# The place numbers of a pick's comparison moved from SBUF to PSUM, the comparison placed ahead of the messages in layer 0

## The chip, the cores and the metric

One core of one Trainium2 chip runs the whole kernel. The metric is the device time of one execution in microseconds, the median of three runs.

## What is computed

Two layers of a graph network over 12,500 nodes of 48 features and 200,000 edges that are sorted by destination:

```
# layer 0
tmp = concat([x[dst], x[src], edge_attr_32], axis=1)        # 48 + 48 + 32 = 128
h   = relu(tmp @ W1 + b1)                                    # 128
msg = h @ W2 + b2                                            # 48
x   = layernorm(x + segment_sum(msg, dst, N))
# layer 1
m   = relu(x[src] + edge_attr_48)
x   = layernorm(x + (1 + eps) * x + segment_sum(m, dst, N))
```

## The kernel before

The edges are cut into 391 groups of 512 (four tiles of 128). As the edges are sorted by destination, the destinations of a group lie in a window of 48 nodes. Per group the kernel needs the source's features of 512 edges. It gets them in two ways.

Most tiles are gathered by GpSimd with an indirect DMA (`gather`, L542): 128 rows at a time out of DRAM, the row numbers read from `src_all`, which lies in SBUF inside `resid_sb`. The rows land in `edge`, a ring of 8 groups, so GpSimd can be at most 8 groups ahead: in layer 0 it waits for the transposes of group g - 8 (`trans`), in layer 1 for the addition of group g - 8 (`sum`, L1070).

The last tile of most groups is a "pick" (126 picks in layer 0, 306 in layer 1): it is computed on TensorE as a one-hot product. `find_places` (L1037, VectorE) compares a row of 128 place numbers, `place_row`, loaded by SyncE and broadcast over 125 partitions, with `places_sb`, a constant of 125 x 10 numbers, and writes ten one-hot matrices of 125 x 128 to `at_place`. `pick_rows` (L830, TensorE) multiplies each with the node features `x1_parts`, in two parts: 20 matmuls of 480 columns per pick, accumulated in one PSUM bank (`ps_early` in layer 0; `ps_h` and `ps_t`, four banks in turn, in layer 1). `select_rows` (L1046 and L1051, VectorE) chooses one of ten columns and writes the rows to `edge`.

Layer 0 goes by pairs of groups. In step p TensorE does: transposes of pair p (L758), the window product (L777), the sums of the messages of pair p - 3 (L732), which wait for `msg`, the output layer of pair p - 2 (L740, into `ps_m`), the hidden layer of pair p - 1 (L791), and the products of a pick or half a pick (L830). VectorE in step p: the selection of a pick that is ready, the windows' copies (L989), the accumulation of pair p - 3 (L971), the one-hots of pair p + 1 (L957, compared with `iota_sb` in SBUF), `offset_messages(p - 2)`, which waits for the output layer and adds b2 to `ps_m` of two groups (L974) and signals `msg`, and then, in three of four steps, the comparison of a later pick (L1037). ScalarE copies the transposes and does the relu of the hidden layer.

Layer 1 goes by groups. VectorE: the addition of gathered rows and edge features (L1070), the one-hots of the next group (L957, here compared with `ps_iota`, a copy of the same numbers in PSUM), every second group two accumulations (L971), then selection and comparison of picks as a plan says. ScalarE does the relu (L660). TensorE: every second group the sums of two groups (L732), and in every group 7 or 8 of the ten chunks of a pick, 14 or 16 matmuls of L830.

Each engine takes its work in the order written; between engines there are semaphores. PSUM has 8 banks. `ps_m` is one of them, 128 partitions by 2 x 4 x 48 numbers; its first 48 columns are `ps_iota` in layer 1, when the output layer is over.

Of the kernel before, what the change touches and what calls it, by code (L numbers as in the profile page):

```python
# [37 lines left out]
ALU = mybir.AluOpType  # L38
# [4 lines left out]
D = 48  # L43
# [3 lines left out]
P = 128  # L47
TILES = 4
GE = P * TILES
UNROLL = 4  # L50
WIN = 48
# [6 lines left out]
CHUNKS = 10  # L58
CN = N // CHUNKS
CB = 10  # L60
NP = CN // CB
# [43 lines left out]
def plan_pairs(first, last):  # L105


    picks, units = [], {}
    for s in range(first, last - 2, 4):
        for begin, end in ((s, s), (s + 1, s + 1), (s + 2, s + 3)):  # L110
            q, each = len(picks), CHUNKS // (end - begin + 1)
            for step in range(begin, end + 1):
                units[step] = [(q, (step - begin) * each + c) for c in range(each)]
            picks.append((2 * (end + 2) + 1, begin - 1, end + 1))
    return picks, units
# [3 lines left out]
PLAN0, PRODUCTS0 = plan_pairs(FIRST_PICK, LAST_PICK)  # L119
# [9 lines left out]
def build(nc, x, xT, src_tiles, dst_tiles, dst_groups, e32, e48, w1, w2, b1, b2, eps, ident, iota, center, normed,  # L129
          src_rows, src_columns, places, earlier, spare, out):  # L130
    ctx = ExitStack()
    with ctx:
        def sb(name, shape, dt=F32):
            return ctx.enter_context(nc.sbuf_tensor(name, shape, dt))

        def pb(name, shape, dt=F32):
            return ctx.enter_context(nc.psum_tensor(name, shape, dt))
# [48 lines left out]
        places_sb = sb("places_sb", [NP, CHUNKS])  # L186
# [38 lines left out]
        ps_as = pb("ps_as", [P, H + WIN])  # L225
        ps_a = [ps_as[0:WIN, 0:H], ps_as[TALL:TALL + WIN, 0:H]]
        ps_s = [ps_as[0:D, H:H + WIN], ps_as[TALL:TALL + D, H:H + WIN]]
        ps_m = pb("ps_m", [P, 2, TILES, D])
        ps_iota = ps_m[:, 0, 0, 0:WIN]
        ps_nodes = pb("ps_nodes", [P, GE])  # L230
        ps_early = pb("ps_early", [P, CB * D])[:, :]
        ps_picked = [ps[:, 0:CB * D] for ps in (*ps_h, *ps_t)]
# [39 lines left out]
        def layer_sems(n):  # L272
            per_slot = {"edges": RING // 2, "window": UNROLL, "rows": RING, "row": PLACED}
            counts = ("onehot", "awin", "stat", "trans", "edgeT", "pre", "h", "msgp", "sum", "msg", "seg", "acc",
                      "parts", "zeroed", "places", "ten", "picked", "staged", "nodes",
                      "resid", "square", "var", "std", "rstd", "norm")
            return {**{w: sems(f"s{n}_{w}", k) for w, k in per_slot.items()}, **{w: sem(f"s{n}_{w}") for w in counts}}
# [6 lines left out]
        S0, S1 = layer_sems(0), layer_sems(1)  # L284
# [40 lines left out]
        def pair(p):  # L325
            return [g for g in (2 * p, 2 * p + 1) if p >= 0 and g < GROUPS]

        def wait_for(eng, s, g):

            if g >= 0:  # L330
                eng.wait_ge(s, g + 1)
# [22 lines left out]
        def turns(q):  # L354

            return q // PLACED + 1
# [543 lines left out]
        def _(dve):  # L900
            def linked(s):

                count = [0]

                def link(ins):
                    count[0] += 1
                    ins.then_inc(s, 1)
                    dve.wait_ge(s, count[0])
                return link

            link = linked(s_prologue)
# [24 lines left out]
            link(nc.vector.tensor_tensor(rel[:, :, :], dst_t.rearrange("p (g t) -> p g t", t=TILES),  # L936
                                         ps_t[0][:, 0:SLOTS].unsqueeze(2).to_broadcast([P, SLOTS, TILES]), ALU.subtract))
            dve.wait_ge(s_const, 16 * N_CONST)
            link(nc.vector.tensor_scalar(res_scale[:, :], res_scale[:, :], 2.0, None, ALU.add))
            def list_places(step):  # L940

                places = col_place[:, 0:SLOTS]
                src_col = src_all.rearrange("p (g t) -> p g t", t=TILES)[:, :, TILES - 1]
                if step == 0:
                    dve.wait_ge(s_first_src, 16)
                    dve.wait_ge(s_src, 16)
                    link(nc.vector.tensor_scalar(places, src_col, 1.0 / CB, 0.5 / CB - 0.5, ALU.mult, ALU.add))
                elif step == 1:
                    link(nc.vector.tensor_scalar(places, places, ROUND, None, ALU.add))
                elif step == 2:  # L950
                    link(nc.vector.tensor_scalar(col_rest[:, :], places, -ROUND, -float(CB), ALU.add, ALU.mult))
                else:
                    nc.vector.tensor_tensor(col_rest[:, :], col_rest[:, :], src_col, ALU.add).then_inc(s_listed, 1)
# [22 lines left out]

            def offset_messages(p):

                if pair(p):
                    wait_for(dve, S0["msgp"], pair(p)[-1])  # L980
                for g in pair(p):
                    add_b2(S0["msg"], g % UNROLL)

# [12 lines left out]
            def steps0(p):  # L996


                for q, (_, _, select) in enumerate(PLAN0):
                    if select == p:  # L1000
                        select_rows(S0, PLAN0, q, [ps_early])
                if p == 3:
                    dve.wait_ge(s_xT, 16 * CHUNKS)
                if pair(p - 3):
                    wait_for(dve, S0["seg"], pair(p - 3)[-1])
                if pair(p):
                    place_windows(p)
                for g in pair(p - 3):
                    accumulate(S0, g)
                if 2 * LISTED <= p < 2 * LISTED + 2:  # L1010
                    for step in range(2):
                        list_places(2 * (p - 2 * LISTED) + step)
                for g in pair(p + 1):
                    onehots(S0, g, iota_sb[:, :])
                if piece_at(p, 6) is not None:
                    divide(S0, piece_at(p, 6), in_psum(piece_at(p, 6)), feats)
                offset_messages(p - 2)
                for q, (_, find, _) in enumerate(PLAN0):
                    if find == p:
                        find_places(S0, q)  # L1020
                if SPLIT_X <= p < SPLIT_X + PIECES // 2:
                    dve.wait_ge(s_rows_x, 16 * CHUNKS)
                    for h in range(2):
                        split((p - SPLIT_X, h), 0)
                c = piece_at(p, 4)
                if c is not None and c[1] == 1:
                    zero_sums(S0["staged"], c[0])
                if piece_at(p, 5) is not None:
                    sum_squares(S0, piece_at(p, 5))
                for m in range(2 * EARLY):  # L1030
                    if p == (2 * ITERS + 1 if m == 2 * EARLY - 1 else max(SPLIT_X1 + m // 3, 2 * (NORM_ITER + m) + 6)):
                        split(divmod(m, 2), PIECES)

            def find_places(S, q):

                dve.wait_ge(S["row"][q % PLACED], 16 * turns(q))
                nc.vector.tensor_tensor(at_place[:, q % PLACED, :, :], place_row[:, q % PLACED, :].unsqueeze(1).to_broadcast([NP, CHUNKS, P]),  # L1037
                                        places_sb[:, :].unsqueeze(2).to_broadcast([NP, CHUNKS, P]), ALU.is_equal).then_inc(S["places"], 1)

            def select_rows(S, picks, q, banks):  # L1040

# [247 lines left out]
```

## Time and profile before

| | us |
|---|---|
| median of 3 runs | 4539.13 (4514.07 to 4543.89) |
| the profiled execution | 4549.85, span 4548.1 |
| layer 0's gathers | 3.9 to 2398.5 |
| layer 1's gathers | 2458.8 to 4496.4 |

The rows of the profile name an engine, a line of the kernel, an operation and what it writes and reads. "Busy" is the time in which an engine works on instructions; "idle before" the time just before them in which it had none, with what ended it. PEclk is the granted clock of TensorE, 1.00 being 2.4 GHz and 0.50 being 1.2 GHz. "issue" is idle time that the profile can't put down to a wait. Matmuls overlap each other, so that their busy time is no measure of their rate; the rate is the number of them (x) in a stretch.

### The profile page before, as it was taken

What the parts mean: (1) busy time and instruction counts of PE and PEld (TensorE: products, weight loads), DVE (VectorE), ACT (ScalarE), POOL (GpSimd) and SP (SyncE); (2) the same over time, 40 slices, a digit from 0 to 9 for tenths busy, and PEclk for the clock granted to TensorE, in tenths of its full rate; (3) what the DMA queues carried; (4) which work ended last, traced back from release to release, by engine and by line L of the source; (5) the groups of instructions that cost most, each with busy time, mean ns of one, the idle gap of its engine ahead of it and who ended that gap; (6) DMA issues with size and microseconds to landing.
All of it is one profiled execution on the core that took longest, in us unless ns stands there. A gap on an engine that the chain in (4) does not pass through costs nothing.

```text
span 4548.1 us, 56486 instructions
## 1 busy us (share of the span) xinstructions
PE 3887.7 (85%) x21170; PEld 3024.4 (66%) x21170; DVE 2132.0 (47%) x4283; ACT 662.7 (15%) x1275; POOL 2835.2 (62%) x2700
## 2 busy tenths in 40 slices
PE   4679889999889889889979798788888897888888
PEld 2457667676667666667757576666777675666677
DVE  1233333333333333333325576556667575665555
ACT  1121212221212222122221000000000000001111
POOL 6666656665656656655553776667667676666563
PEclk8678878887878888888877898888889898988787
DMA  4122211221211222222211222122222122222221
GB/s 97 30 32 33 33 29 31 33 34 31 31 30 31 33 33 32 33 30 33 36 30 35 41 48 45 40 41 48 44 45 47 39 50 42 44 44 45 45 48 39
DMA packets 407402, 178.33 MB, mean 39 GB/s; under 512 B 279172, under 2 KB 406290, under 8 KB 407026
## 3 DMA queue, kind: packets, MB, share of 16 engines
q0 software_dynamic: 86272, 66.43, 10.5%
q1 hardware_dynamic: 318738, 107.75, 10.4%
q8 instruction: 170, 2.79, 0.3%
q14 instruction: 108, 0.88, 0.1%
q10 hardware_dynamic: 2114, 0.49, 0.1%
HBM read 169.43 MB, written 5.00 MB: 38 GB/s over the span
## 4 chain that ended last, share of the span: by engine, by line
PE 66%; another core or an unknown queue 15%; issue 11%; DVE 7%; POOL 0%; DMA 0%; ACT 0%; DVEq 0%; SPq 0%; POOLq 0%
PE ps_h L830 12%; PE ps_t L830 12%; PE ps_early L830 12%; PE ps_m L740 8%; PE ps_h L791 8%; PE ps_as L732 6%; PE ps_t L758 4%; DVE picked L1046 2%; PE ps_as L777 2%; PE ps_nodes L840 2%; DVE at_place L1037 1%; DVE edge L957 1%; DVE acc L971 1%; DVE pre L1070 1%
## 5 line engine op out<-in xcount | busy, mean ns | idle before, releaser
L542 POOL DMA_INDIRECT edge<-x,resid_sb x1438 | 1442.6, 1003 | 956.4 <-PE ps_t L758 470.7
L542 POOL DMA_INDIRECT edge<-x_dram,resid_sb x1258 | 1392.4, 1107 | 705.5 <-issue 374.2
L830 PE MATMUL ps_h<-x_parts,at_place 125*128 125x480 f32 x3080 | 782.9, 405 | 84.3 <-issue 77.6
L830 PE MATMUL ps_early<-x_parts,at_place 125*128 125x480 f32 x2520 | 735.2, 436 | 105.8 <-issue 76.0
L830 PE MATMUL ps_t<-x_parts,at_place 125*128 125x480 f32 x3040 | 779.9, 408 | 50.9 <-issue 49.6
L830 PEld LDWEIGHTS ps_h<-x_parts,at_place 125*128 125x128 f32 x3080 | 612.8, 202 | 215.2 <-issue 111.9
L830 PEld LDWEIGHTS ps_t<-x_parts,at_place 125*128 125x128 f32 x3040 | 603.3, 202 | 182.1 <-issue 83.5
L830 PEld LDWEIGHTS ps_early<-x_parts,at_place 125*128 125x128 f32 x2520 | 508.7, 204 | 323.5 <-issue 221.7
L1037 DVE TENSOR_TENSOR at_place<-place_row,places_sb 125x1280 fp32r<-125x1280 f32 x432 | 640.7, 1483 | 1.7 <-DMA place_row<-rows_dram 0.8
L732 PE MATMUL ps_as<-edge,msg 128*48 128x48 f32 x6256 | 381.9, 224 | 203.9 <-issue 148.2
L732 PEld LDWEIGHTS ps_as<-edge,msg 128*48 128x48 f32 x6256 | 309.6, 135 | 320.6 <-issue 241.3
L791 PE MATMUL ps_h<-edgeT,w_edge 128*128 128x512 f32 x782 | 513.6, 788 | 8.0 <-issue 7.7
L740 PE MATMUL ps_m<-w_sb,hT 128*128 128x48 f32 x3128 | 487.0, 317 | 22.6 <-issue 18.2
L989 DVE COPY w_edge<-ps_as 48x128 f32<-48x128 f32 x391 | 112.3, 287 | 795.9 <-remote 551.0
L740 PEld LDWEIGHTS ps_m<-w_sb,hT 128*128 128x128 f32 x3128 | 458.5, 231 | 38.4 <-issue 22.0
L971 DVE TENSOR_TENSOR acc<-acc,ps_as 48x48 f32 x782 | 157.2, 201 | 670.8 <-remote 466.5
L645 ACT ACTIVATE hT<-ps_h,b_sb 128x512 f32<-128x512 f32 x391 | 258.9, 686 | 1357.1 <-remote 843.6
L660 ACT ACTIVATE msg<-pre 128x192 f32<-128x192 f32 x391 | 142.8, 365 | 1679.9 <-DVE pre L1070 1269.6
L758 PE MATMUL ps_t<-ident_sb,edge 128*128 128x128 f32 x1564 | 253.9, 309 | 129.9 <-issue 96.4
L974 DVE TENSOR_TENSOR msg<-ps_m,b_sb 128x192 f32<-128x192 f32 x391 | 121.7, 353 | 475.9 <-remote 429.5
L758 PEld LDWEIGHTS ps_t<-ident_sb,edge 128*128 128x128 f32 x1564 | 215.6, 160 | 182.8 <-issue 128.5
L1051 DVE TENSOR_REDUCE edge<-picked 128x48 f32<-128x480 f32 x432 | 282.1, 653 | 14.9
(63 smaller groups left out, 1778.1 us busy)
## 6 DMA issues: line engine op xcount, KB each, us to landing
e_sb<-e SPq DMA_DIRECT2D x196, 192.0 KB
place_row<-rows_dram SPq DMA_DIRECT2D x432, 62.5 KB
edge<-e SPq DMA_DIRECT2D x196, 128.0 KB
edge<-x,resid_sb POOLq DMA_INDIRECT x1438
edge<-x_dram,resid_sb POOLq DMA_INDIRECT x1258
x_win<-xT SPq DMA_DIRECT2D x391, 9.0 KB
acc<-xT SPq DMA_DIRECT2D x10, 234.4 KB
feats<-x SPq DMA_DIRECT2D x10, 234.4 KB
```

The source lines that it names most:

```text
L542: pool.indirect_dma_start(out=cols, out_offset=None, in_=rows_of, in_offset=bass.IndirectOffsetOnAxis(ap=index, axis=0)).then_inc(done, 16)
L645: nc.scalar.activation(hT[:, g % 2, :], ps_h[g % 2][:, :], ACT.Relu, bias=b1_sb[:, :]).then_inc(S0["h"], 1)
L660: nc.scalar.activation(msg[:, u, :, :], pre1[:, u, :, :], ACT.Relu).then_inc(S1["msg"], 1)
L732: last = nc.tensor.matmul(ps_s[g % 2], lhsT=msg[:, g % UNROLL, t, :], rhs=edge[:, g % RING, t, 0:WIN], start=(t == 0), stop=(t == TILES - 1))
L740: last = nc.tensor.matmul(ps_m[:, g % 2, t, :], lhsT=hT[:, g % 2, t * P:(t + 1) * P], rhs=w2_sb[:, :], start=True, stop=True)
L758: last = nc.tensor.transpose(ps_t[g % 2][:, t * P:(t + 1) * P], edge[:, g % RING, t, :], ident_sb[:, :])
L791: nc.tensor.matmul(ps_h[g % 2][:, :], lhsT=w_edge[:, g % UNROLL, :], rhs=edgeT[:, g % UNROLL, :], start=True, stop=True).then_inc(S0["pre" ...
L830: last = nc.tensor.matmul(banks[q % len(banks)], lhsT=at_place[:, q % PLACED, c, :], rhs=x1_parts[:, c, part, :], start=(c == 0 and part = ...
L971: nc.vector.tensor_tensor(acc[0:D, bass.ds(first, WIN)], acc[0:D, bass.ds(first, WIN)], ps_s[g % 2], ALU.add).then_inc(S["acc"], 1)
L974: nc.vector.tensor_tensor(msg[:, slot, :, :], ps_m[:, slot % 2, :, :], b2_sb[:, :].unsqueeze(1).to_broadcast([P, TILES, D]), ALU.add).then ...
L1037: nc.vector.tensor_tensor(at_place[:, q % PLACED, :, :], place_row[:, q % PLACED, :].unsqueeze(1).to_broadcast([NP, CHUNKS, P]), places_sb ...
L1051: nc.vector.tensor_reduce(edge[:, group % RING, TILES - 1, D:2 * D], picked[:, :, :], AX.X, ALU.add).then_inc(S["picked"], 1)
```

## The change

The bank `ps_m` is widened by ten columns and named `ps_out`. The new columns, on 125 partitions, are `ps_places`; VectorE copies `places_sb` there once, before the layers. `find_places` compares with `ps_places` in place of `places_sb`, in both layers. In layer 0 the comparison reads the bank that TensorE's output layer writes, so it is moved to where TensorE can't be writing: into `offset_messages`, behind the wait for the output layer and ahead of the additions of b2. The step in which it stands is the same (`offset_messages(p - 2)` of step p takes the picks with `find == p`). The additions of b2, and the signal `msg` with them, then come behind it.

```diff
-        ps_m = pb("ps_m", [P, 2, TILES, D])
-        ps_iota = ps_m[:, 0, 0, 0:WIN]
+        ps_out = pb("ps_out", [P, 2 * TILES * D + CHUNKS])
+        ps_m = ps_out[:, 0:2 * TILES * D].rearrange("p (g t f) -> p g t f", g=2, t=TILES)
+        ps_iota = ps_out[:, 0:WIN]
+        ps_places = ps_out[0:NP, 2 * TILES * D:]
...
             dve.wait_ge(s_const, 16 * N_CONST)
+            link(nc.vector.tensor_copy(ps_places, places_sb[:, :]))
...
                 if pair(p):
                     wait_for(dve, S0["msgp"], pair(p)[-1])
+                for q, (_, find, _) in enumerate(PLAN0):
+                    if find == p + 2:
+                        find_places(S0, q)
                 for g in pair(p):
                     add_b2(S0["msg"], g % UNROLL)
...
                 offset_messages(p - 2)
-                for q, (_, find, _) in enumerate(PLAN0):
-                    if find == p:
-                        find_places(S0, q)
...
-                                        places_sb[:, :].unsqueeze(2).to_broadcast([NP, CHUNKS, P]), ALU.is_equal).then_inc(S["places"], 1)
+                                        ps_places.unsqueeze(2).to_broadcast([NP, CHUNKS, P]), ALU.is_equal).then_inc(S["places"], 1)
```

## Rows read from the trace of the kernel before

**Rows 1.** The page: busy time of the engines

```profile
PE 3887.7 (85%) x21170; PEld 3024.4 (66%) x21170; DVE 2132.0 (47%) x4283; ACT 662.7 (15%) x1275; POOL 2835.2 (62%) x2700
```

**Rows 2.** The page: the chain that ended last, shares by engine

```profile
PE 66%; another core or an unknown queue 15%; issue 11%; DVE 7%; POOL 0%; DMA 0%; ACT 0%; DVEq 0%; SPq 0%; POOLq 0%
```

**Rows 3.** Single lines: count, duration in ns (min/median/max), first and last start

```profile
L1037 DVE TENSOR_TENSOR at_place<-place_row,places_sb x432: 1480/1482/1541, 281.7 to 4515.1; 125x1280 fp32r<-125x1280 f32 x144
...
L542 POOL DMA_INDIRECT edge<-x,resid_sb x1438: 942/947/2182, 3.9 to 2398.5; - x180
L542 POOL DMA_INDIRECT edge<-x_dram,resid_sb x1258: 942/947/2258, 2458.8 to 4496.4; - x180
```

**Rows 4.** Timelines of POOL and DVE: start us, duration us, instruction

```profile
3036.67 0.94 POOL L542 DMA_INDIRECT edge<-x_dram,resid_sb  x1 [8.15 <-DVE pre L1070]
3037.92 2.14 POOL L542 DMA_INDIRECT edge<-x_dram,resid_sb  x1 [0.30 <-issue]
...
3037.18 0.65 DVE L1051 TENSOR_REDUCE edge<-picked 128x48 f32<-128x480 f32 x1
3037.75 1.48 DVE L1037 TENSOR_TENSOR at_place<-place_row,places_sb 125x1280 fp32r<-125x1280 f32 x1
```

**Rows 5.** Gathers by layer (280 to 2400, 2459 to 4500): busy, mean ns, idle

```profile
L542 POOL DMA_INDIRECT edge<-x,resid_sb x1256 | 1267.8, 1009 | 853.3 <-PE ps_t L758 438.2 <-issue 347.3 <-remote 67.7
...
L542 POOL DMA_INDIRECT edge<-x_dram,resid_sb x1258 | 1392.4, 1107 | 705.5 <-issue 374.2 <-DVE pre L1070 272.0 <-DMA x_dram<-feats 59.3
```

**Rows 6.** Waits of layer 1: us in total, times, longest

```profile
POOL edge L542 <- DVE pre L1070: 272.0, 66, 10.0
...
DVE pre L1070 <- DMA edge<-x_dram,resid_sb: 4.2, 3, 2.2
```

**Rows 7.** L830 alone by stretches: window, length, PE and PEld busy (count), clock, DMA

```profile
2924.00:2944.00 20.00, 18.08 (x81) 14.65 (x80) 1.00 0.27 62
2945.00:2957.70 12.70, 7.80 (x23) 4.44 (x23) 0.82 0.12 20
...
3016.00:3028.00 12.00, 6.24 (x12) 3.43 (x13) 0.59 0.13 19
...
3054.00:3064.00 10.00, 6.56 (x24) 3.84 (x22) 1.00 0.14 23
```

**Rows 8.** Timelines of POOL and PE at the ends of two slow stretches

```profile
3027.57 0.95 POOL L542 DMA_INDIRECT edge<-x_dram,resid_sb  x1 [0.30 <-issue]
...
3031.64 5.35 PE L830 MATMUL ps_t<-x_parts,at_place 125*128 125x480 f32 x16
...
3063.09 0.94 POOL L542 DMA_INDIRECT edge<-x_dram,resid_sb  x1 [0.30 <-issue]
...
3066.26 2.76 PE L830 MATMUL ps_t<-x_parts,at_place 125*128 125x480 f32 x6 [0.33 <-issue]
```

**Rows 9.** The one-hots, L957: duration in ns (min/median/max), layer 0 and layer 1

```profile
L957 DVE TENSOR_TENSOR edge<-iota_sb,rel x391: 343/347/359, 19.8 to 2420.8; 128x192 f32<-128x192 f32 x196
L957 DVE TENSOR_TENSOR edge<-ps_m,rel x391: 343/352/360, 2447.1 to 4527.5; 128x192 f32<-128x192 f32 x196
```

**Rows 10.** Waits of layer 0 (280 to 2400): us in total, times, longest

```profile
POOL edge L542 <- PE ps_t L758: 438.2, 105, 10.0
...
PE ps_as L732 <- DVE msg L974: 7.9, 5, 3.9
```

**Rows 11.** Timeline of a pair step of layer 0

```profile
1114.81 5.86 PE L830 MATMUL ps_early<-x_parts,at_place 125*128 125x480 f32 x20
1115.34 0.62 DVE L974 TENSOR_TENSOR msg<-ps_m,b_sb 128x192 f32<-128x192 f32 x2 [4.78 <-remote]
1115.88 1.48 DVE L1037 TENSOR_TENSOR at_place<-place_row,places_sb 125x1280 fp32r<-125x1280 f32 x1
...
1121.89 0.78 PE L732 MATMUL ps_as<-edge,msg 128*48 128x48 f32 x16
```

**Rows 12.** L1037's engine, idle before it (us, times)

```profile
  DMA place_row<-rows_dram: 0.8, 2
```

## The prediction

> **What bounds the kernel now.** I read the page first: TensorE is busy in 85% of the span, GpSimd in 62% [rows 1]. Then the chain that ended last: 66% of it lies on TensorE, 26% on "issue" and "unknown queue", only 7% on VectorE and nothing on POOL or a DMA [rows 2]. By that page the change, which touches one comparison on VectorE and through it GpSimd, should be worth nothing. So the question is what stands in those 26%.
>
> The comparison (L1037, `at_place`) takes 1480 to 1541 ns, median 1482: nothing ever holds it up. The gathers of GpSimd (L542) have a median of 947 ns in both layers, but maxima of 2182 and 2258 [rows 3]. The timeline shows when: a gather that began at 3037.92, 0.17 us after the comparison began at 3037.75, took 2.14 us, 1.19 more than its neighbour at 3036.67 which met none [rows 4]. Both inputs of the comparison (`place_row`, `places_sb`) are in SBUF, and the gather reads its indices from SBUF. So I read this as a lock that VectorE holds and the gather waits for. Grouped by layer: 1256 gathers took 1267.8 us in layer 0 and 1258 took 1392.4 us in layer 1 [rows 5]. At 947 ns each they would take 1189.4 and 1191.3, so 78 and 201 us are stall.
>
> Is the stall on the path? Directly, no. In layer 1 GpSimd itself waits 272.0 us (66 times) for L1070, because it may run only 8 groups ahead, and L1070 waits 4.2 us in the whole layer for a gather [rows 6]. Indirectly, I think yes, and this is what decides. L830 goes at two speeds. From 2924 to 2944 there were 81 matmuls in 20 us, 0.247 us each. From 2945.0 to 2957.7 there were 23 in 12.7 us, from 3016 to 3028 12 in 12 us, from 3054 to 3064 24 in 10 us, in the last of these at a granted clock of 1.00 [rows 7]. In these stretches TensorE waits for nothing that the profile shows ("issue"), VectorE waits for TensorE, and GpSimd goes on gathering every 1.25 us. They end when GpSimd stops: the last gather of one run is over at 3028.52 and from 3031.64 on sixteen matmuls follow each other with no gap; the next run's last is over at 3064.03, and six follow from 3066.26 [rows 8]. Counted in the timeline, layer 1 has some 35 slow stretches, 6 to 20 us long, and nearly all end 1 to 3 us after the last gather of a run. So while TensorE crawls it is GpSimd's remaining backlog that sets how long.
>
> How large is this? At full rate layer 1's 306 picks of 20 matmuls take 6120 x 0.247 = 1512 us; the sums (L732) add at most 0.78 us per pair of groups [rows 11], 152 us. That is 1664 of layer 1's 2038 us (2458.8 to 4496.4 [rows 3]); 374 are left for crawling, the slower clock behind it and real waits. A gather follows the last after 1.25 us [rows 4], so GpSimd free of stalls needs 1258 x 1.25 = 1572 us, with them 1773. TensorE at full rate (1664 / 391 groups = 4.26 us) is thus faster than GpSimd with stalls (4.53) and slower than GpSimd without (4.02). Now each fast stretch builds a backlog; without stalls it would build none.
>
> **The change part by part.**
> - *One input of L1037 in PSUM.* The duration: the same kind of operation with its numbers in SBUF takes 347 ns (layer 0's L957) and with them in PSUM 352 ns (layer 1's) [rows 9]. 5 ns x 432 comparisons = 2 us of VectorE; bounds 0 and, if the cost grew with elements (1280 against 192), 33 ns x 432 = 14 us. VectorE is off the path, I take 2. The Trainium skill ("Perfetto Trace Analysis", Optimizing Scalar/DVE Operations) speaks against the change here: about 60 ns of access overhead on SBUF, 125 on PSUM. By it the price would be an estimated 65 ns x 432 = 28 us; the trace shows 5 ns for L957, and I go by the trace.
> - *The lock goes.* With one SBUF input I expect gathers at 947 ns beside the comparison, as they are beside layer 1's L957, which has one SBUF input. Of the 78 us in layer 0, L957 (391 times 347 ns, still two SBUF inputs) keeps a share. The chance of being hit and the wait both grow with duration: 126 x 1.48² = 276 against 391 x 0.347² = 47, so 85%, say 60 us, goes; in layer 1 nearly all of the 201.
> - *How much of that is time.* Bounds: nothing (if crawling ends by itself) and 261 us (all). In layer 1 a run of gathers between two waits holds 201/66 = 3.0 us of stall, in long ones over 6, and the crawl at its end is 10 to 16 us: long enough to be shortened by all of it. But some runs end without a crawl, and there GpSimd only waits longer. I take two thirds: 134 us. In layer 0 GpSimd waits 438.2 us (105 times) for the transposes [rows 10], runs are short, and I take a third: 20 us.
> - *The comparison ahead of the messages in layer 0.* 126 times the two additions of L974 start 1.48 us later, and behind them the sums of the next step on TensorE, with everything queued behind those: output layer, hidden layer, products. Slack as it is now: the additions end at 1115.96, the first sum that wants them is at 1121.89, 5.9 us later, because the matmuls of L791 and twenty of L830 (1114.81 on, 5.86 us), then the transposes, come first [rows 11]. With ten products at full clock it is near 3 us. Only where VectorE is late already is it short: TensorE waits for L974 5 times, 7.9 us in all [rows 10]. I take 5 such waits plus a few near ones, 8 us; bounds 0 and 126 x 1.48 = 187. The comparison also waits for its row (L1037 waited 0.8 us for DMA in all [rows 12]), now ahead of the messages: nothing. The products get their comparison 0.6 us earlier: nothing, they start later anyway. `places` is copied to PSUM once: under 1 us.
>
> Sum: 4549.85 (the profiled execution) - 134 - 20 + 8 + 2 = 4406. That execution lies 11 us above the median of the runs, 4539.13, so against the median 4395.
>
> **The rivals.**
> - *TensorE crawls for reasons of its own.* If a slow stretch has a length of its own and GpSimd merely runs out of work in it, the stalls are hidden as the chain says (POOL 0% [rows 2]) and only the 10 us of costs remain: 4540 to 4550. For it: the onsets don't coincide with anything I can name. Against it: the crawls' ends so close behind the gathers'.
> - *The lock stays.* The comparison still has one SBUF input and writes SBUF. If the gathers waited for that: 4539 + 10 = 4549. Against it: the gather of 3036.67 took its 0.94 us although the reduction L1051, which reads one tensor of SBUF and writes SBUF, began in it at 3037.18 [rows 4], and the medians of 947 ns hold beside all the other work of VectorE. The Trainium skill ("SBUF — State Buffer", Who interferes with whom) sets the lock by two SBUF inputs against an engine that reads SBUF, but adds as an inference that descriptor generation needs the write side and so isn't held by such an operation. By that inference the change would free nothing; the 2.14 us gather contradicts it.
> - *The messages come too late (the other side).* In layer 0 the additions are 1.48 us later in 126 steps. It decides if more than two thirds of the steps had no slack: 187 - 20 = +167 at worst, break-even against layer 1's 134 at 104 steps; were layer 1's gain nil as in the first rival, 45 steps cost over 1%: 4600. Against it the 5.9 us above.
> - *Denser gathers make it crawl oftener (the other side too).* It crawls only while gathers flow. 35 crawls of 12 us; half as many again cost 17 x 9 = 150 us and eat the gain: 4560. Layer 0, whose gathers are nearly unstalled already, loses no more per gather, which speaks against.
>
> **How the numbers follow.** Forecast 0.64 (its own range 4310 to 4480), TensorE on its own 0.20, lock stays 0.05, messages late 0.05, denser gathers 0.06. The low end: all 261 us less 30 for costs and shorter crawls; the high end takes in the two cases of no change: 4310 to 4550. About 1% (45 us) is what a measurement of this kernel can tell from no change. Faster by more: 0.64 less 0.02 for a small gain, 0.62. Slower: half of the last two and the tail, 0.09. The same: 0.29.
>
> **What would show it.** L1037 still near 1.49 us; the gathers of layer 1 at a mean near 950 ns and a maximum near 1.0 to 1.3 us; in layer 0 what is left of the stall at L957. GpSimd's wait for L1070 per time up, its runs shorter; fewer or shorter stretches of "issue" on L830. In layer 0 TensorE's wait for L974 under 20 us. The forecast is wrong if the gathers are freed and layer 1 still takes 2040 us: then the crawl isn't GpSimd's.

## The result: slower by 3%

| | before | after |
|---|---|---|
| median, us | 4539.3 (4514 to 4556) | 4674.8 (4650 to 4719) |
| ratio | | 1.031, 95% interval 1.027 to 1.035 |
| the profiled execution's span | 4548.1 | 4709.9 |
| gathers of layer 0 | 3.9 to 2398.5 | 3.9 to 2432.8 |
| gathers of layer 1 | 2458.8 to 4496.4 (2038) | 2489.9 to 4662.5 (2173) |

Of the 162 us between the profiled executions 135 lie in layer 1 and 34 in layer 0, less a few at the ends. The profiled execution after lies 37 us above the median of its runs, the one before 11 us. The page after, first the busy times, then the chain that ended last, then two groups of instructions:

```profile
PE 3971.5 (84%) x21170; PEld 3040.0 (65%) x21170; DVE 2125.0 (45%) x4284; ACT 670.1 (14%) x1275; POOL 2579.7 (55%) x2700
...
PE 56%; another core or an unknown queue 21%; issue 12%; DVE 11%; DVEq 0%; ACT 0%; DMA 0%; SPq 0%
...
L544 POOL DMA_INDIRECT edge<-x,resid_sb x1438 | 1381.8, 961 | 1051.5 <-PE ps_t L760 547.7
L544 POOL DMA_INDIRECT edge<-x_dram,resid_sb x1258 | 1197.7, 952 | 1032.0 <-DVE pre L1074 589.7
```

The lines have moved by a few: the gather is L544 now, the products L832, the sums L734, the comparison L1041. The comparison and the gathers alone (count, min/median/max in ns, first and last start in us):

```profile
L1041 DVE TENSOR_TENSOR at_place<-place_row,ps_out x432: 1474/1478/1491, 280.1 to 4678.5; 125x1280 fp32r<-125x1280 f32 x144
...
L544 POOL DMA_INDIRECT edge<-x,resid_sb x1438: 942/947/1577, 3.9 to 2432.8; - x180
L544 POOL DMA_INDIRECT edge<-x_dram,resid_sb x1258: 941/947/1332, 2489.9 to 4662.5; - x180
```

So the change did what it was made for: the gathers of layer 1 lost 195 of their 201 us of stall (1197.7 against 1392.4 in [rows 5]), their maximum fell from 2258 to 1332 ns [rows 3], and the comparison is no dearer (median 1478 ns against 1482). GpSimd has 256 us less to do. It waits it all away: 589.7 us for L1074 against 272.0 [rows 6], and the kernel is slower.

The waits of layer 1 (us in total, times, longest), before (2459 to 4500), then after (2480 to 4700), show who pays:

```profile
DVE acc L971 <- remote: 466.5, 104, 26.7
...
PE ps_as L732 <- issue: 133.6, 149, 2.6
...
PE ps_h L830 <- issue: 77.6, 89, 2.9
...
PE ps_t L830 <- issue: 49.6, 80, 2.3
```

```profile
DVE acc L974 <- remote: 740.2, 128, 21.6
POOL edge L544 <- DVE pre L1074: 589.7, 112, 8.0
...
PE ps_h L832 <- issue: 129.7, 190, 2.2
...
PE ps_t L832 <- issue: 107.7, 147, 2.9
...
PE ps_as L734 <- issue: 53.1, 62, 2.6
```

VectorE stands before its accumulation of TensorE's sums for 740 us in place of 467. The profile says "remote", that is, it found no releaser; that it is the sums is read from the order of the program. TensorE's "issue" on the products is 237 us against 127 before. On the sums it fell from 134 to 53, so all of it together grew by only 30 us: instructions that come late also stretch what counts as busy, and the starts tell more than the idle time. The timeline from 3052 on shows one slow stretch from its start to its end, first GpSimd, then TensorE:

```profile
3052.00 0.95 POOL L544 DMA_INDIRECT edge<-x_dram,resid_sb  x1 [0.31 <-issue]
...
3053.25 0.95 POOL L544 DMA_INDIRECT edge<-x_dram,resid_sb  x1 [0.30 <-issue]
...
3053.59 0.60 PE L734 MATMUL ps_as<-edge,msg 128*48 128x48 f32 x12
...
3055.20 0.23 PE L734 MATMUL ps_as<-edge,msg 128*48 128x48 f32 x1 [1.01 <-issue]
...
3056.59 0.20 PE L734 MATMUL ps_as<-edge,msg 128*48 128x48 f32 x1 [1.16 <-issue]
...
3057.31 0.20 PE L734 MATMUL ps_as<-edge,msg 128*48 128x48 f32 x1 [0.52 <-issue]
...
3059.51 0.94 POOL L544 DMA_INDIRECT edge<-x_dram,resid_sb  x1 [0.30 <-issue]
...
3060.11 0.56 PE L832 MATMUL ps_h<-x_parts,at_place 125*128 125x480 f32 x1 [0.63 <-issue]
...
3061.55 1.24 PE L832 MATMUL ps_h<-x_parts,at_place 125*128 125x480 f32 x2 [0.15 <-issue]
...
3062.95 7.32 PE L832 MATMUL ps_h<-x_parts,at_place 125*128 125x480 f32 x22 [0.15 <-issue]
```

Twelve matmuls of the sums come at full speed (0.60 us), then TensorE gets one or two instructions every 0.7 us, in the middle of a row of matmuls with no semaphore between them. It begins 10 us after GpSimd took up its gathers again (3044.49) and ends 2.5 us after the last gather is over (3060.45). The kernel before had the same stretches, but in the run of gathers that began at 2965.0, with a gather held up every few, its crawl (so the prediction calls a slow stretch) came only after 50 us.

The whole of layer 1, read from the traces in the same way, says the same. Two products with nothing between them start 0.22 us apart at full clock and 0.4 us at half. Starts more than 0.48 us apart, which neither clock explains, number 231 of 5889 before and 431 after. What all such pairs take beyond 0.22 us comes to 292 us before and 494 after, the clock's part included.

### The profile page after: what moved, and what is told of

Read it like the earlier page. It is cut to its first block, busy times and chain, and to the rows that moved or that the text cites. A ratio compares the mean times of both kernels' runs of the same rounds, so it can differ in the third digit from the quotient of the medians.

```text
span 4709.9 us, 56613 instructions
## 1 busy us (share of the span) xinstructions
PE 3971.5 (84%) x21170; PEld 3040.0 (65%) x21170; DVE 2125.0 (45%) x4284; ACT 670.1 (14%) x1275; POOL 2579.7 (55%) x2700
## 4 chain that ended last, share of the span: by engine, by line
PE 56%; another core or an unknown queue 21%; issue 12%; DVE 11%; DVEq 0%; ACT 0%; DMA 0%; SPq 0%
PE ps_t L832 11%; PE ps_h L832 11%; PE ps_early L832 10%; PE ps_h L793 6%; PE ps_out L742 6%; PE ps_as L734 5%; PE ps_t L760 3%; DVE picked L1050 3%; DVE at_place L1041 2%; DVE edge L960 2%; PE ps_as L779 1%; PE ps_nodes L842 1%; DVE pre L1074 1%; DVE acc L974 1%
## 5 line engine op out<-in xcount | busy, mean ns | idle before, releaser
L544 POOL DMA_INDIRECT edge<-x,resid_sb x1438 | 1381.8, 961 | 1051.5 <-PE ps_t L760 547.7
L544 POOL DMA_INDIRECT edge<-x_dram,resid_sb x1258 | 1197.7, 952 | 1032.0 <-DVE pre L1074 589.7
L832 PE MATMUL ps_h<-x_parts,at_place 125*128 125x480 f32 x3080 | 830.1, 417 | 137.0 <-issue 129.7
L832 PE MATMUL ps_t<-x_parts,at_place 125*128 125x480 f32 x3040 | 825.5, 422 | 109.9 <-issue 107.7
L832 PE MATMUL ps_early<-x_parts,at_place 125*128 125x480 f32 x2520 | 761.9, 448 | 119.7 <-issue 84.0
L832 PEld LDWEIGHTS ps_h<-x_parts,at_place 125*128 125x128 f32 x3080 | 626.5, 207 | 300.5 <-issue 196.2
L832 PEld LDWEIGHTS ps_t<-x_parts,at_place 125*128 125x128 f32 x3040 | 628.1, 211 | 261.2 <-issue 159.6
L832 PEld LDWEIGHTS ps_early<-x_parts,at_place 125*128 125x128 f32 x2520 | 524.2, 211 | 370.0 <-issue 255.6
L1041 DVE TENSOR_TENSOR at_place<-place_row,ps_out 125x1280 fp32r<-125x1280 f32 x432 | 639.9, 1481 | 210.8 <-remote 192.9
L742 PE MATMUL ps_out<-w_sb,hT 128*128 128x48 f32 x3128 | 464.0, 305 | 36.4 <-issue 34.7
L734 PE MATMUL ps_as<-edge,msg 128*48 128x48 f32 x6256 | 363.9, 223 | 149.4 <-ACT msg L662 65.5
L734 PEld LDWEIGHTS ps_as<-edge,msg 128*48 128x48 f32 x6256 | 300.1, 134 | 259.1 <-issue 146.1
L742 PEld LDWEIGHTS ps_out<-w_sb,hT 128*128 128x128 f32 x3128 | 435.0, 220 | 46.2 <-issue 33.1
L793 PEld LDWEIGHTS ps_h<-edgeT,w_edge 128*128 128x128 f32 x782 | 168.8, 237 | 203.4 <-issue 202.2
L642 ACT ACTIVATE edgeT<-ps_t 128x512 f32<-128x512 f32 x391 | 221.5, 597 | 516.3 <-PE ps_t L760 331.8
```

The costliest lines, as they stand in the source:

```text
L544: pool.indirect_dma_start(out=cols, out_offset=None, in_=rows_of, in_offset=bass.IndirectOffsetOnAxis(ap=index, axis=0)).then_inc(done, 16)
L642: nc.scalar.activation(edgeT[:, g % UNROLL, :], ps_t[g % 2][:, :], ACT.Copy).then_inc(S0["edgeT"], 1)
L734: last = nc.tensor.matmul(ps_s[g % 2], lhsT=msg[:, g % UNROLL, t, :], rhs=edge[:, g % RING, t, 0:WIN], start=(t == 0), stop=(t == TILES - 1))
L742: last = nc.tensor.matmul(ps_m[:, g % 2, t, :], lhsT=hT[:, g % 2, t * P:(t + 1) * P], rhs=w2_sb[:, :], start=True, stop=True)
L793: nc.tensor.matmul(ps_h[g % 2][:, :], lhsT=w_edge[:, g % UNROLL, :], rhs=edgeT[:, g % UNROLL, :], start=True, stop=True).then_inc(S0["pre" ...
L832: last = nc.tensor.matmul(banks[q % len(banks)], lhsT=at_place[:, q % PLACED, c, :], rhs=x1_parts[:, c, part, :], start=(c == 0 and part = ...
```

## Experiments

The theory formed on seeing this (A in the expectations) is that gathers which follow each other without a break starve TensorE of instructions, and that the stalls of the old comparison were such breaks. The rivals: the new order in layer 0 (B), the reading of PSUM (C), GpSimd's time (D), TensorE's own instruction stream (E). The kernel before was timed again beside each of five sets of runs. It took 4539 to 4554 us beside the first three (twelve runs) and 4423 and 4438 beside the last two, so ratios count between sets. Why is not known: the fourth set bears the same chip number as the first.

### Which half of the change costs

Kernel `order_only`: the move in layer 0 with the numbers left in SBUF. Kernel `psum_layer1`: PSUM in layer 1 only, layer 0 as before.

```diff
# order_only, against the kernel before
                     wait_for(dve, S0["msgp"], pair(p)[-1])
+                for q, (_, find, _) in enumerate(PLAN0):
+                    if find == p + 2:
+                        find_places(S0, q)
...
-                for q, (_, find, _) in enumerate(PLAN0):
-                    if find == p:
-                        find_places(S0, q)
# psum_layer1, against the changed kernel (and the move undone)
-                                        ps_places.unsqueeze(2)...
+                                        (ps_places if S is S1 else places_sb[:, :]).unsqueeze(2)...
```

> The kernel before with the comparison of layer 0 moved ahead of the additions of b2, its numbers still in SBUF. Theory A (the loss comes from gathers that follow each other unbroken, and TensorE crawls behind them): the gathers are stalled as before, so the time stays within 1% of before, 4520 to 4570, with at most 10 to 20 us from the order. Rival B (the messages come too late in layer 0): layer 0's part of the loss, about 30 us in the profiles, is here whole or more. Neither expects the 135 us of layer 1.

> The changed kernel with layer 0 put back (comparison in its old place, numbers in SBUF); only layer 1 compares with PSUM. Theory A: the loss of layer 1, 100 to 140 us, is here: 4640 to 4680. Rival B (order in layer 0): no loss, about 4540. In the profile gathers of layer 1 at a mean near 952 ns, of layer 0 near 1003.

Measured: `order_only` 4541.5, ratio 0.998 (0.994 to 1.001). `psum_layer1` 4686.0, ratio 1.031 (1.026 to 1.036). The order costs nothing; PSUM in layer 1, where nothing but the comparison's operand changed, is enough for the whole loss. The medians show no part of layer 0 (4686 without its change, 4675 with it). The profiles hint at one: without pauses there, the last gather of layer 0 starts at 2379 to 2399 us in the five kernels of these first sets that keep the old operand in layer 0, `order_only` among them, and at 2403 to 2434 in the eight that compare with PSUM. So losing the stalls of layer 0 may have cost some 30 us as well.

### Without gathers, and with something else in their place

Kernel `no_gather1` leaves out layer 1's gathers and the wait for them. `pool_busy1` puts a memset of the same length in the place of each. `half_rows1` gathers 64 rows in place of 128. `half_products1` drops the second part of each product of layer 1.

```diff
# no_gather1
-                    for t in range(gathered(S, g)):
+                    for t in range(0 if S is S1 else gathered(S, g)):
# pool_busy1, in layer 1 (shortened: the wait for the memset before is left out here)
-                        gather(edge[:, g % RING, t, D:2 * D], ...)
+                        nc.gpsimd.memset(pause[:, :], 0.0).then_inc(s_pause, 1)      # pause: 128 x 992
# both
-                    dve.wait_ge(S1["rows"][g % RING], landed(S1, g))
# half_rows1, in layer 1
-                        gather(edge[:, g % RING, t, D:2 * D], rows_of, src_of(i, u, t), ...)
+                        gather(edge[0:64, g % RING, t, D:2 * D], rows_of, src_of(i, u, t)[0:64], ...)
# half_products1
-                    for part in range(PARTS):
+                    for part in range(1 if S is S1 else PARTS):
```

> The changed kernel without any gather in layer 1 (the rows of edge keep what layer 0 left, so layer 1 sums wrong features; all else is done). Theory A: TensorE never crawls, layer 1 takes near TensorE's full rate, 1650 to 1750 us in place of 2170, the whole 4150 to 4270. Rival E (TensorE's slow stretches come from its own instruction stream): the stretches stay and layer 1 takes 2000 us or more.

> The changed kernel with each gather of layer 1 replaced by a memset of 128 x 992 numbers on GpSimd, near 0.95 us like a gather, but with no descriptors written and nothing moved (edge keeps layer 0's rows, so layer 1 sums wrong features). Theory A1 (it is the descriptors or the rows moved that starve TensorE): no slow stretches, the whole near the 4047 of the kernel without gathers, at most 4150. Theory A2 (any busy GpSimd does it): slow stretches as before, 4600 to 4700.

> The changed kernel with gathers of 64 rows in place of 128 in layer 1 (the other half of the rows keeps layer 0's values, wrong features). If the gather's own length on GpSimd falls with its rows (0.95 us to 0.6 or so) and the harm goes with descriptors, TensorE crawls about half as much: 4300 to 4450. If the gather keeps its length and its cadence, and the harm goes with the number of gather instructions, the time stays within 1% of the changed kernel, 4630 to 4720.

> The changed kernel with only the first part of each product in layer 1, 10 matmuls per pick in place of 20 (the second part, the rest of the features' precision, is left out). TensorE then has 756 us less to do in layer 1 and GpSimd's 1572 us is the bound. If the slow stretches come with the gathers whatever TensorE's load: they stay, and layer 1 takes clearly more than GpSimd's 1572, 1800 or more, the whole 4300 or more. If they need TensorE at full demand: layer 1 takes 1600 to 1700 and the whole 4100 to 4200.

Measured: `no_gather1` 4047.4, 0.889 (0.884 to 0.893), from two executions. The other three were timed once each: `pool_busy1` 4070, `half_rows1` 4752, `half_products1` 4478 (beside 4423 of the kernel before in that set). The stretch from 2500 to 4000 of `no_gather1` (length; busy time of PE, PEld, DVE, ACT and POOL with counts; clock; DMA), and what GpSimd did in `pool_busy1`:

```profile
2500.00:4000.00 1500.00, 1500.00 (x9020) 1255.99 (x9019) 1211.06 (x2067) 155.38 (x414) 0.00 (x0) 0.99 0.14 39
```

```profile
L564 POOL MEMSET pause<- 128x992 f32 x1258 | 1167.1, 928 | 431.2 <-DVE pre L1083 312.8 <-DMA x_dram<-feats 58.6
```

Without gathers TensorE is busy in all of the 1500 us at a granted clock of 0.99. From the first addition of layer 1 (L1074) to the last it takes 1563 us, in place of 2199 in the changed kernel and 2068 in the kernel before. The products' "issue" is gone from the waits, and 6 starts are more than 0.48 us apart, not 431. With GpSimd as busy as ever, but with memsets, it is the same: 1563 us and 6 starts. So the slow stretches come with the gathers, and E falls. VectorE's wait for the gathered rows is left out with them in both, but in the changed kernel no instruction waited for a gather. With half the rows per gather GpSimd's instruction is hardly shorter:

```profile
L544 POOL DMA_INDIRECT edge<-x_dram,resid_sb x1258: 892/900/1357, 2494.4 to 4700.9; - x180
```

From its first gather to its last layer 1 takes 2206 us there, a little more than the 2173 with 128 rows. So the harm doesn't shrink with the rows moved; by this one execution it goes with the gather instructions, which here start 1.21 us apart. With half the matmuls TensorE needs an estimated 756 us less in layer 1 (3060 at 0.247 us) and still the gathers take 1997 us (2443.0 to 4439.9), against the 1572 of unbroken gathers. Part of this is other waits and a lower clock (0.70 to 0.75). But 305 of 2843 pairs of products start more than 0.48 us apart: the starving doesn't need TensorE at full demand.

Three of these times lie outside what was expected, on the side of the alternative that came true: `psum_layer1` 6 us above, `half_rows1` 32 above, `no_gather1` 103 below, as TensorE's full rate had been taken too low.

### Pauses given back to the changed kernel

A memset into an unused tile ahead of the gathers of a group; its width sets the pause. `pace_after`: 512 columns (0.54 us), layer 1. `pace_after_long`: 992 columns (0.94 us). `pace_after_rare`: four of 512 ahead of every fourth group. `pace_fine`: two columns (0.12 us) ahead of every second gather.

```diff
                     pool.sem_inc(s_passed, 1)
+                    if S is S1:
+                        if g > 0:
+                            pool.wait_ge(s_pause, g)
+                        nc.gpsimd.memset(pause[:, :], 0.0).then_inc(s_pause, 1)
                     for t in range(gathered(S, g)):
```

> The changed kernel with a pause on GpSimd ahead of the gathers of each group of layer 1: a memset of 128 x 512 numbers in an unused tile, some 0.5 us, about what the lock cost per group before (201 us over 391 groups). Theory A: the pauses do what the stalls did, layer 1 goes back towards its 2038 us and the whole to 4540 to 4620 although GpSimd has more to do. Rival C (reading PSUM in the comparison slows TensorE, by itself): no change or slower, 4675 or more. Rival D (GpSimd's time is on the path): slower by up to the 200 us of pauses.

> The changed kernel with a tiny memset (128 x 2) on GpSimd ahead of every second gather of layer 1: a break of about 0.4 us each 2.5 us, 250 us in all, where the kernel before had its 201 us of stalls. Theory A (gathers without breaks starve TensorE): 4520 to 4580, like the kernel before. If it is only the lock, and not the breaks it made, that helped: 4675 or more, GpSimd's own time added.

> The changed kernel with a pause of about 0.93 us (memset of 128 x 992) on GpSimd ahead of each group of layer 1: 364 us of pauses, nearly the 201 of stalls and 213 of pauses that the paced kernel before had together. If only the rate of gathers counts, TensorE's slow stretches vanish and GpSimd bounds layer 1 near 1258 x 1.25 + 391 x 1.0 = 1960 us: 4440 to 4490, faster than the kernel before. If the lock itself (a gather held beside the comparison) was what helped, it stays above 4560.

> The changed kernel with the pauses of pace_after (0.54 us per group) put together: 2.2 us ahead of every fourth group. The average rate of gathers is the same as there. In the changed kernel TensorE crawls some 10 us after gathers begin to follow each other; a fourth group comes after 16 us. If what counts is an unbroken row of some 8 gathers, this is slower than pace_after's 4616: 4630 to 4680. If the average rate alone counts: 4600 to 4630.

| kernel | pause | median, us | ratio to before (95%) | layer 1's gathers, us |
|---|---|---|---|---|
| after | none | 4674.8 | 1.031 (1.027 to 1.035) | 2173 |
| pace_fine | 0.12 per 2 gathers | 4680.5 | 1.034 (1.029 to 1.040) | 2156 |
| pace_after | 0.54 per group | 4615.6 | 1.012 (1.008 to 1.017) | 2094 |
| pace_after_rare | 4 x 0.53 per 4 groups | 4617.8 | 1.018 (1.011 to 1.025) | 2105 |
| pace_after_long | 0.94 per group | 4378.4 | 0.964 (0.959 to 0.969) | 1891 |

Giving GpSimd more to do makes the kernel faster, by 59 us with 211 us of pauses and by 296 us with 370. C and D fall: the comparison reads PSUM in all of these, and GpSimd's time costs only where TensorE isn't starved. My expectation for `pace_fine` was wrong, for a plain reason: the tiny memset hid in the 0.30 us between gathers. They start 1.25 us apart with it and without it, so that run had no breaks at all and tests nothing. A memset of 0.54 us moves the next gather from 1.25 to 1.65 us, one of 0.94 us to 2.05. The breaks are thus 0.40 us per group in `pace_after`, 156 us in all against the 201 us of stalls that were lost, and 0.80 in `pace_after_long`, 313 us. That is one reason why `pace_after` wins back less than half of the loss; whether it is the whole reason is not shown. `pace_after_long` beat its 4440 to 4490 because the expectation took 1.0 us for a break in place of 0.80. `pace_after_rare` shows no gain or loss against the same pauses spread: the average counts, as far as this one pair tells. The gain isn't in proportion to the pause. Groups of GpSimd and waits of layer 1 in `pace_after_long`:

```profile
L546 POOL DMA_INDIRECT edge<-x_dram,resid_sb x1258 | 1195.6, 950 | 328.5 <-issue 328.0 <-DVE pre L1084 0.3
L564 POOL MEMSET pause<- 128x992 f32 x391 | 369.6, 945 | 55.7 <-DMA x_dram<-feats 55.5
```

```profile
DVE pre L1084 <- DMA edge<-x_dram,resid_sb: 539.4, 253, 6.9
POOL edge L546 <- issue: 317.7, 1217, 0.3
```

The roles have changed: GpSimd waits 0.3 us for VectorE, and VectorE waits 539 us for gathers. Layer 1 is 1195.6 + 328.5 + 369.6 = 1894 us of GpSimd and nothing else.

### Pauses for the kernel before, and both layers

`pace_before` (0.54 us, layer 1) and `pace_small` (0.33 us, layer 1) are the kernel before with pauses on top of its stalls, `pace_both` has 0.54 in both layers. `after_both`, `after_both_768`, `after_both_864` and `after_both_long` are the changed kernel with 0.94/0.54, 0.75/0.54, 0.84/0.84 and 0.94/0.94 us in layers 1/0; `before_both_long` is the kernel before with 0.94/0.94. The edit is the one above with other widths, and for both layers without its condition. A number in brackets is the kernel before in the same set, where it isn't 4539 to 4554.

> The kernel before with the same pause of 0.54 us ahead of each group's gathers in layer 1, on top of the stalls. GpSimd then needs 1258 x 1.25 + 201 + 391 x 0.84 = 2102 us for layer 1, more than the 2038 it took. If breaks are what TensorE needs, its slow stretches nearly vanish and GpSimd becomes the bound: 4600 to 4640. If layer 1 has its length from TensorE's slow stretches alone, 4540 or less.

> The kernel before with a pause of 0.32 us (memset of 128 x 256) ahead of each group of layer 1, in place of 0.54. GpSimd's floor falls by 86 us to about 1880. If TensorE still doesn't crawl: 4370 to 4420. If the slow stretches come back: 4450 to 4540.

> The kernel before with the pause of 0.54 us ahead of each group in both layers. Layer 0's gathers take 1438 x 1.25 = 1800 us, with stalls 1880 and with the pauses 2090, against 2395 in which GpSimd waits 438 us for TensorE. If TensorE's slow stretches in layer 0 come from the gathers too, 4330 to 4430 (layer 0 gains 20 to 120 us); if not, the pauses hide in GpSimd's waits and it is 4450 as with the pause in layer 1 alone.

> The changed kernel with pauses on GpSimd ahead of each group: 0.93 us in layer 1 and 0.54 us in layer 0. Layer 0 of the paced kernel before gained some 90 us by its pauses; if layer 0 of the changed kernel starves in the same way, and its lock is gone, it gains 60 to 120 here: 4260 to 4320, the fastest so far. If layer 0 with 0.54 us and no lock stays as starved as layer 1 was with 0.54 and no lock: 4350 to 4400.

> The same as after_both with 0.75 us (memset of 128 x 768) in layer 1. GpSimd's own time falls by 75 us. If there is no threshold between 0.75 and 0.93: 75 us faster than after_both. If there is one: slower than after_both, up to the 240 us between 4616 and 4378.

> after_both_long with 0.82 us in place of 0.93 in both layers; GpSimd needs 782 x 0.11 = 86 us less. If it stays free of slow stretches: ratio 0.905. If the edge lies between: above 0.93.

> The changed kernel with 0.93 us ahead of each group in both layers. GpSimd needs 1438 x 1.25 + 391 x 0.95 = 2170 us for layer 0, 225 less than layer 0 took. If 0.93 us is what it takes without the lock, as in layer 1: 4200 to 4260; if layer 0 needs less, GpSimd bounds it and this is no better than after_both.

> The kernel before, lock and old order kept, with 0.93 us of pause ahead of each group in both layers, the same as after_both_long (ratio 0.923 to the kernel before). GpSimd is then the bound of both layers, so the stalls that the change takes away (some 200 us in layer 1, 60 in layer 0) are paid in full: ratio 0.97 to 0.985, 200 to 260 us slower than after_both_long. If the stalls hide even so: the same 0.92.

| kernel | median, us | ratio to before (95%) | gathers of layer 0 end, us | layer 1's gathers, us |
|---|---|---|---|---|
| pace_small | 4475.2 | 0.986 (0.981 to 0.991) | 2391 | 1988 |
| pace_before | 4452.8 | 0.982 (0.978 to 0.986) | 2383 | 1972 |
| pace_both | 4360.0 | 0.960 (0.955 to 0.966) | 2282 | 1964 |
| after_both_768 | 4309.3 (before 4422.9) | 0.971 (0.965 to 0.976) | 2313 | 1908 |
| after_both | 4266.9 (4422.9) | 0.961 (0.956 to 0.967) | 2304 | 1889 |
| before_both_long | 4294.5 (4438.0) | 0.967 (0.962 to 0.971) | 2221 | 2016 |
| after_both_864 | 4131.0 (4438.0) | 0.930 (0.925 to 0.934) | 2198 | 1847 |
| after_both_long | 4097.1 (4422.9) | 0.923 (0.918 to 0.929) | 2140 | 1888 |

The kernel before was starved too: a pause of 0.54 us in each group of layer 1 makes it 1.8% faster, in both layers 4%. With 0.33 us it gains 1.4%; GpSimd waits 124 us for VectorE again, which is the expectation's "slow stretches come back". For `pace_before` the first alternative's mechanism came true and its time didn't: the slow stretches nearly vanish and GpSimd is the bound, but with 1422.6 us of gathers, 213 of pauses and 329 of idle time, 1964 in all. The 2102 had counted 0.84 us per pause.

How the spacing of the gathers and the slow stretches hang together can be read from the traces. A run here is a row of gathers and pauses of layer 1 in which GpSimd is never idle for more than 0.6 us. A slow stretch is counted where four gaps of over 0.48 us between starts on TensorE lie within 5 us, waits for semaphores included.

| kernel | mean us from gather to gather in a run | runs | with a slow stretch | its median onset, us after the run began |
|---|---|---|---|---|
| half_rows1 | 1.21 | 140 | 67 | 9 |
| after | 1.26 | 136 | 69 | 12 |
| pace_after | 1.36 | 99 | 54 | 15 |
| pace_after_rare | 1.39 | 99 | 51 | 12 |
| order_only | 1.41 | 59 | 38 | 20 |
| before | 1.42 | 53 | 33 | 31 |
| after_both_768 | 1.43 | 40 | 22 | 33 |
| pace_small | 1.48 | 26 | 20 | 46 |
| pace_after_long | 1.50 | 1 | 0 | none |

The wider apart the gathers, the longer TensorE lasts before it crawls, and the fewer the crawls. The medians are rough, as `before` and `order_only` show, whose gathers are held up alike. It is no law of the mean alone: `pace_after_rare`, with its breaks put together, crawls a little sooner than `pace_after`; `after_both_864`, at 1.47 us with pauses and no stalls, has no slow stretch either, and `pace_before`, at 1.56 us with stalls and pauses together, still has three.

Paced alike, the change is worth what it was made for. `after_both_long` came in under its expected 4200 to 4260 and `before_both_long`, at 0.967, just under its 0.97; `after_both_864` stands at the edge named for it. With 0.94 us in both layers the changed kernel stands at 0.923 and the kernel before at 0.967, 4.5% apart; in the profiles 1888 against 2016 us in layer 1 and 2140 against 2221 in layer 0. GpSimd in `before_both_long`, then in `after_both_long`:

```profile
L544 POOL DMA_INDIRECT edge<-x,resid_sb x1438 | 1467.9, 1021 | 383.6 <-issue 381.3 <-PE ps_t L767 1.8 <-remote 0.5
L544 POOL DMA_INDIRECT edge<-x_dram,resid_sb x1258 | 1321.9, 1051 | 328.6 <-issue 328.6
```

```profile
L546 POOL DMA_INDIRECT edge<-x,resid_sb x1438 | 1382.2, 961 | 383.5 <-issue 373.2 <-PE ps_t L769 6.2 <-remote 4.1
L546 POOL DMA_INDIRECT edge<-x_dram,resid_sb x1258 | 1193.0, 948 | 328.6 <-issue 328.6
```

In both GpSimd waits for nobody, so the 129 and 86 us by which the gathers are shorter are the 128 and 81 us by which the layers are. The stall was a cost all the time; it was covered by a larger one that it also kept down.

The best pause differs by layer: from 0.94 to 0.84 us layer 1 gained 40 us (1888 to 1847, still bound by GpSimd, which waits 0.7 us for VectorE) and layer 0 lost 58 (2140 to 2198). 0.84 in layer 1 with 0.94 in layer 0 was not tried. `after_both_768` against `after_both` says no threshold is clean: with 0.75 layer 1 took 1908, and GpSimd began to wait for VectorE again (103 us, 14.8 ahead of gathers and 88.6 ahead of pauses).

`after_both_long` is the version that beats both: 7.7% under the kernel before in the same set. Of this the pauses alone, in the kernel before, give 3.3%; without them the change loses 3%.

## Why the prediction was wrong, point by point

- **The lock.** Right. L1041 no longer holds a gather, as [rows 4] led one to expect; in layer 1 the 259 gathers that began within an old comparison had a median of 1822 ns, the 294 within a new one 947. Layer 0 keeps 20 us of stall, 18 of it in gathers that began within L960 (L957 before), against the 18 I left it. The Trainium skill ("SBUF — State Buffer", Who interferes with whom) ties the hold to two SBUF inputs against an engine that reads SBUF, and the trace agrees (medians of 1822 and 947 ns). Its inference that descriptor generation isn't held by such an operation does not agree with the 201 us of stall.
- **The price of PSUM.** I took 5 ns; the median went from 1482 to 1478, the mean of layer 0's 126 from 1483 to 1488. The 65 ns worked out from the Trainium skill ("Perfetto Trace Analysis", Optimizing Scalar/DVE Operations) are not seen here; the measurement decides.
- **The order in layer 0.** I took 8 us. It is 0.998 (0.994 to 1.001), nothing; TensorE's wait for the messages stayed at 6.7 us (7.9 in [rows 10]).
- **"How much of that is time": two thirds.** This is the step that failed, and it failed in sign. I had read that TensorE crawls until GpSimd's run of gathers is over, which is right, and that a smaller backlog shortens the crawl. I took the onset of the crawls as given. But the onset hangs on the spacing of the gathers: with unstalled gathers a crawl began a median of 12 us into a run and there were 69, with stalled ones it took 31 us (50 in the run from 2965) and there were 33. So in place of a gain of 144 us (134 and 20, less 10 of costs) the median rose by 135. The stalls bought TensorE more than they cost GpSimd. The bounds I gave, nothing and 261 us of gain, had no loss below nothing, although the row that the argument rested on (TensorE slow while gathers flow [rows 7, 8]) says by itself that denser gathers can hurt.
- **The rates under it.** I counted the sums twice: the 0.247 us per product came from a stretch in which the sums ran as well (129 instructions, 81 of them products). `no_gather1` puts TensorE's full rate at 1563 us for layer 1, not 1664, or 4.00 us per group, beside 4.02 for GpSimd without stalls. "With stalls a backlog, without none" thus had no margin, and crawls, slower clock and waits together cost some 500 us of the 2068 from the first addition to the last.
- **The chance.** The rival "denser gathers make it crawl oftener" was the right one and had 0.06. What I held against it, that layer 0 with its nearly unstalled gathers loses no more per gather, was false: layer 0 was starved as well, for pauses of 0.94 us in each group let its gathers end at 2140 us in the changed kernel, against 2387 in `half_products1`, which has the same layer 0 without pauses and ran in the same set. Its size, 4560, was off as well: it took half as many crawls again where there were twice as many, and it still credited the gain of the stalls.
- **TensorE on its own.** Excluded by `no_gather1`: 4047 us, and no slow stretch in layer 1 (6 late starts against 431).

What stays open is by what path a gather starves TensorE. Shown is that it takes gathers and not a busy GpSimd, and, by one execution, that halving their rows doesn't help; that it shows as one or two instructions per 0.7 us on TensorE within a row of matmuls, that it takes 9 to 14 us of unstalled gathers (the middle four fifths of the crawls of the changed kernel, in runs between waits of over 1 us) and is over 1 to 3 us after the last gather, and that it doesn't need TensorE at full demand. That these are fetches or dispatches of TensorE's instructions delayed by what a gather writes fits all of this, but was only argued.

## What to carry to other kernels

A stall on an engine that isn't the bound may be throttling it to the good of the one that is: before taking it away, ask what the freed engine will do more densely and which rows show somebody suffering while it works. When a busy engine goes slow "on issue" in time with another engine's DMA gathers, leave the work out or pace it once. Here a pause of 0.94 us per group of three or four gathers took the changed kernel from 1.031 to 0.923 of the kernel before, and the kernel before to 0.967. And a change that fails can be right behind another one: measure it again when the bound has moved.

## What the runs showed of the hardware

- Indirect gathers issued by GpSimd every 1.25 us slow TensorE from a product every 0.25 us to one in 0.4 to 1.0 us ([rows 7]), after 9 to 14 us, at a granted clock of 1.00 as at 0.59. The additions of layer 1 take 1563 us without gathers and 2199 with them.
- A memset of 0.93 us in the place of each gather does no harm (4070 us against 4047 with nothing in its place, and 1563 us of layer 1 in both).
- A gather of 64 rows takes GpSimd 900 ns, one of 128 rows 947.
- A memset of 2 columns took 0.12 us, 512 columns 0.54, 992 columns 0.94 on GpSimd. Part of it fits into the 0.30 us that otherwise pass between two gathers: from the start of one to the start of the next it was 1.25 us with none or with 2 columns between, 1.65 with 512 and 2.05 with 992.
- A `tensor_tensor` of 125 x 1280 takes 1482 ns with two inputs in SBUF and 1478 with one of them in PSUM; a gather that starts within the former takes 1822 ns (median of 259), within the latter 947 (of 294).
